# Two of seven layer-1 groups as three high/low passes instead of one fp32 product

### What is the reference?

```python
x = x0                                     # (1024, 40, 16), gathered from 40 tables
for k in (k0, k1, k2):                     # k0: 128x40x40, k1 and k2: 128x128x40
    x = einsum('bhd,bmd,ohm->bod', x, x0, k)
    outputs.append(sum(x, axis=-1))
h = concatenate([*outputs, dense_ctx])     # 384 + 16
h = relu(h @ W_top1 + b_top1); h = relu(h @ W_top2 + b_top2)
y = h @ W_top3
```

### What was edited?

From the fifth quad on (quads 4 to 31), groups 0 and 1 of layer 1 are computed as three float32r passes (high by high, low weights by high rows, high weights by low rows). ScalarE copies the first pair product (120x1024) to `rows_high`, rounded; VectorE subtracts it from the product in place, which leaves the low part. Both operands of that subtraction lie in SBUF. The weights are split once, in block 4. The pair products of an ordinary quad move from slots -20, -13, -6, 2 to -20, -10, -4, 3. The other five groups stay fp32.

```diff
+SPLIT_FROM, SPLIT_GROUPS = 4, PAIRS[0][1]
...
-FRONT = {"first": (-24,), "pair": (-20, -13, -6, 2), "layer1": (1, 3, 5, 7, 8, 10, 11), "scalars": (17,),
-         "ec": (17,), "x1_high": (12,), "x1_low": (13,), "z1": (14,)}
+FRONT = {"first": (-24,), "pair": (-20, -10, -4, 3), "layer1": (1, 3, 5, 7, 8, 10, 11), "scalars": (17,),
+         "ec": (17,), "x1_high": (12,), "x1_low": (13,), "z1": (14,), "rows_high": (-16,), "rows_low": (-7,)}
-FRONT_OF_4 = {**FRONT, "first": (-17,), "pair": (-15, -11, -6, 2)}
+FRONT_OF_4 = {**FRONT, "first": (-17,), "pair": (-15, -11, -6, 2), "rows_high": (-12,), "rows_low": (-9,)}
...
-    for _v in range(1, len(UNITS)):
+    for _v in range(SPLIT_FROM + 1 if _name.startswith("rows") else 1, len(UNITS)):
...
-        rotated_even = sb("rotated0", [P, GROUPS + 1, QC])
+        rotated_even, rotated_low = shared("rotated0", [P, GROUPS + 1, QC])
+        rows_low = [rotated_low, rotated_late]
+        rows_high = sb("rows_high", [GP, SPLIT_GROUPS, QC], F32R)
+        k0h = sb("k0h", [GP, SPLIT_GROUPS, P], F32R)
+        k0l = sb("k0l", [GP, SPLIT_GROUPS, P], F32R)
...
+        k0h_ready, k0l_ready, rows_high_ready, rows_low_ready = (
+            sem("k0h_ready"), sem("k0l_ready"), sem("rows_high_ready"), sem("rows_low_ready"))
...
+                if n >= SPLIT_FROM and g < SPLIT_GROUPS:
+                    pe.wait_ge(k0l_ready, 1)
+                    pe.wait_ge(rows_low_ready, n - SPLIT_FROM + 1)
+                    nc.tensor.matmul(x1_ps[:], k0h[:, g, :], rows_high[:, g, :], start=(g == 0), stop=False)
+                    nc.tensor.matmul(x1_ps[:], k0l[:, g, :], rows_high[:, g, :], start=False, stop=False)
+                    nc.tensor.matmul(x1_ps[:], k0h[:, g, :], rows_low[n % 2][0:GP, g, :], start=False, stop=False)\
+                        .then_inc(l1_step, 1)
+                    return
...
+            def take_rows(v):
+                n, at, cols = UNITS[v]
+                act.wait_ge(pair_ready, len(PAIRS) * v + 1)
+                act.wait_ge(l1_step, GROUPS * (v - 1) + SPLIT_GROUPS)
+                nc.scalar.copy(rows_high[:], rotated[n % 2][0:GP, 0:SPLIT_GROUPS, :]).then_inc(rows_high_ready, 1)
...
+                        elif name == "rows_high":
+                            take_rows(v)
+                    if (b, u) == (4, 0):
+                        act.wait_ge(k0_ready, 1)
+                        nc.scalar.copy(k0h[:], k0s[:, 0:SPLIT_GROUPS, :]).then_inc(k0h_ready, 1)
...
+            def take_rows(v):
+                n, at, cols = UNITS[v]
+                dve.wait_ge(rows_high_ready, n - SPLIT_FROM + 1)
+                nc.vector.tensor_tensor(rows_low[n % 2][0:GP, 0:SPLIT_GROUPS, :], rotated[n % 2][0:GP, 0:SPLIT_GROUPS, :],
+                                        rows_high[:].bitcast(F32), ALU.subtract).then_inc(rows_low_ready, 1)
...
+                        elif name == "rows_low":
+                            take_rows(v)
+                    if (b, u) == (4, 4):
+                        dve.wait_ge(k0h_ready, 1)
+                        nc.vector.tensor_tensor(k0l[:], k0s[:, 0:SPLIT_GROUPS, :], k0h[:].bitcast(F32), ALU.subtract)\
+                            .then_inc(k0l_ready, 1)
```

### Where does the old version spend its time?

How to read it: one execution, slowest core, us unless ns; L and a number is a source line. 1 busy time by engine, 2 the same in 40 slices (tenths; PEclk the granted TensorE clock), 3 DMA queues, 4 the chain that set the end, 5 groups by cost and what they waited for, 6 DMA issues and landing times.

```text
span 1299.3 us, 20745 instructions
## 1 busy us (share of the span) xinstructions
PE 1259.5 (97%) x5498; PEld 939.3 (72%) x5498; DVE 1014.6 (78%) x2940; ACT 869.1 (67%) x2839; POOL 970.1 (75%) x842
## 2 busy tenths in 40 slices
PE   2999999999999999999999999999999999999978
PEld 1676777777787777777787777777777777877766
DVE  4888888888758888888847888888856888678843
ACT  4666777777547777777747777777745777577832
POOL 7878898888758888888847888888856888655700
PEclk9999999999999999999999999999999999999989
DMA  6423632222321222333321333332213332220100
GB/s 177 100 66 85 171 71 47 50 63 66 70 69 32 52 63 67 70 70 70 70 54 18 70 71 70 70 67 66 50 31 69 71 68 55 41 49 3 45 1 1
DMA packets 130175, 81.17 MB, mean 62 GB/s; under 512 B 91192, under 2 KB 98872, under 8 KB 129929
## 3 DMA queue, kind: packets, MB, share of 16 engines
q1 hardware_dynamic: 119666, 77.08, 24.6%
q0 software_dynamic: 10240, 2.64, 2.8%
q10 hardware_dynamic: 150, 0.12, 0.0%
HBM read 73.23 MB, written 3.94 MB: 59 GB/s over the span
## 4 chain that ended last, share of the span: by engine, by line
PE 90%; POOL 3%; DVE 2%; DMA 2%; issue 1%; ACT 1%; SPq 0%; POOLq 0%; ACTq 0%; DVEq 0%
PE x_ps L505 14%; PE y_dve L526 11%; PE y_dve L527 11%; PE y_act L526 11%; PE y_dve L528 10%; PE y_act L527 10%; PE y_act L528 10%; PE g_ps L557 6%; PE g_ps L543 3%; POOL e L428 2%; POOL partial L468 1%; DVE partial L771 1%; DMA rotated<-e_rows 1%; PE x_ps L543 1%; DVE x L783 1%
## 5 line engine op out<-in xcount | busy, mean ns | idle before, releaser
L648 ACT ACTIVATE scaled<-y_act,ec 128x128 f32<-128x128 f32 x2556 | 731.9, 372 | 368.1 <-PE y_act L528 367.1
L771 DVE SCALAR_TENSOR_TENSOR partial<-y_dve,ec,partial 128x128 f32<-128x128 f32 x2544 | 699.2, 339 | 226.2 <-PE y_dve L528 207.4
L468 POOL TENSOR_TENSOR partial<-partial,scaled 128x512 f32<-128x512 f32 x383 | 495.7, 1294 | 99.3 <-ACT scaled L648 72.7
L428 POOL DMA_INDIRECT e<-in_table,ids_all x320 | 306.6, 958 | 56.4 <-issue 23.3
L526 PE MATMUL y_dve<-k1h,x1h 128*128 128x512 f32 x641 | 324.3, 506 | 1.2 <-DVE x1l L744 1.0
L526 PE MATMUL y_act<-k1h,x1h 128*128 128x512 f32 x639 | 282.4, 442 | 1.2 <-issue 1.2
L527 PE MATMUL y_dve<-k1l,x1h 128*128 128x512 f32 x641 | 251.3, 392 | 0.0
L528 PE MATMUL y_dve<-k1h,x1l 128*128 128x512 f32 x641 | 250.2, 390 | 0.0
L527 PE MATMUL y_act<-k1l,x1h 128*128 128x512 f32 x639 | 249.8, 391 | 0.0
L528 PE MATMUL y_act<-k1h,x1l 128*128 128x512 f32 x639 | 249.1, 390 | 0.0
L468 POOL TENSOR_TENSOR partial<-scaled 128x512 f32<-128x512 f32 x128 | 165.7, 1294 | 109.3 <-ACT scaled L648 101.6
(11 more groups left out here) (137 smaller groups left out, 638.0 us busy)
## 6 DMA issues: line engine op xcount, KB each, us to landing
rotated<-e_rows SPq DMA_DIRECT2D x93, 560.0 KB
rotated<-e_rows SPq DMA_DIRECT2D x93, 80.0 KB
e<-in_table,ids_all POOLq DMA_INDIRECT x320, 6.4
ebd<-ec SPq DMA_DIRECT2D x256, 10.0 KB
G<-in_k_t SPq DMA_DIRECT2D x5, 512.0 KB, 5.5
k<-in_k_t SPq DMA_DIRECT2D x1, 2560.0 KB, 16.2
e_rows<-e SPq DMA_DIRECT2D x31, 80.0 KB, 2.4
e_rows<-e SPq DMA_DIRECT2D x31, 40.0 KB, 2.8
```

Of the source, the lines that this page charges most:

```text
L428: pool.indirect_dma_start(e[n % 3][:, g * D:(g + 1) * D], None, table, bass.IndirectOffsetOnAxis(ap=ids_all[:, n, g:g + 1], axis=0))\
L468: nc.gpsimd.tensor_tensor(into, first, scaled[:, i % RING, :], ALU.add).then_inc(sum_step, 1)
L648: ins = nc.scalar.activation(scaled[:, i % RING, k * P:(k + 1) * P], y_act[i % YA][:, k * P:(k + 1) * P], ACT.Copy, scale=ec[n % 4][:, j, ...
L771: nc.vector.scalar_tensor_tensor(out=into, in0=y_dve[i % YD][:, k * P:(k + 1) * P], scalar=ec[n % 4][:, j, m:m + 1], in1=into if c else su ...
```

### How fast was the old version?

| | |
|---|---|
| profiled execution | 1300.99 us, span 1299.3 us, granted clock 0.996 |
| TensorE matmul busy | 1259.5 us (97%), 90% of the chain that ended last |
| VectorE, ScalarE, GpSimd busy | 1014.6 (78%), 869.1 (67%), 970.1 us (75%) |
| chunk work of VectorE (L771) | 2544 of 339 ns mean, which overlap |
| sums of GpSimd (L468) | 383 + 128 of 1294 ns |
| pair products (L739) | 132, mean 1048 ns |
| fp32 products of layer 1 (L505) | 462 records, two for one product, mean 583 ns |

### What happened to the run time?

The kernel needs nearly the same time, 0.33% more.

The changed kernel takes 1306.14 us (median of 9 runs, 1305.08 to 1313.85) against 1302.5 us before (9 runs on the same chip); the ratio is 1.0033, with a 95% interval of 1.0017 to 1.0049. It became a little slower.

A forecast was written before the change was run, and what follows sets the result against it. TensorE was taken to bound the kernel ahead of layer 1: 9.5 us saved by three passes, less some 2.5 us of waits for VectorE, leaves about 7 us, so 1296.5 us, with a range of 1289 to 1314 us.

The forecast's parts named there:

- TensorE sets the pace: Ahead of a quad's layer 1 TensorE is always busy; three passes for each of 56 fp32 products save 9.5 us.
- The subtraction takes 1.14 us like a pair product: On VectorE, each quad's added 120x1024 subtraction was sized by the pair product of that size, some 1.14 us.
- the three banks just suffice: With pair products moved, y_dve's three banks just suffice; TensorE waits about 0.1 us a quad at slot 0, some 2.5 us in all.
- ScalarE's copy was counted as free: A 120x1024 copy added on ScalarE for each quad; the forecast named it but gave it no time.
- The way to the other side: VectorE's subtraction, both operands in SBUF, waits half a GpSimd sum: 0.65 us a quad, 18 us, near 1314 us; chance 0.3.

### Why was the forecast wrong?

The kernel became slower by 0.33% (1306.14 against 1302.5 us) where 1296.5 us was forecast. **The main cause is the low-part subtraction on VectorE: it reads both operands from SBUF, and in 23 of 28 quads it starts in the midst of a GpSimd sum and so takes some 1.56 us instead of 1.21, in a stretch where VectorE has no idle time and TensorE waits for it.** With one operand of it read from PSUM, and nothing else altered, it took 1.22 us beside the same sums, a quad took 35.53 instead of 35.86 us, and the kernel 1299.31 us: faster than before.

The account of one plain quad (one in which TensorE does no layer 3), from one quad's first layer-1 product to the next one's, in us. Each row is a run that differs from the row above it in that step; the two runs without the subtraction read the high rows again in the third pass. All are means of the 23 plain quads after the split begins; 22 of these hold a meeting, which costs some 0.35 each.

| step | quad | step's part |
|---|---|---|
| before | 35.66 | |
| pair products moved | 35.61 | -0.05 |
| two fp32 products as three passes each | 35.23 | -0.38 |
| ScalarE's copy of the high rows | 35.34 | +0.11 |
| subtraction, one operand in PSUM | 35.53 | +0.19 |
| subtraction, both operands in SBUF | 35.86 | +0.33 |

- *TensorE sets the pace, and a product falls from 0.86 to 0.69 us, 9.5 us in all.* Right. The passes start 0.23 us apart, and with neither copy nor subtraction in the later quads (the copy in the fifth quad only) the kernel took 1291.7 us, some 10 us less than before.
- *The subtraction takes 1.14 us like a pair product, and with the moved slots the three banks just suffice, so that TensorE waits 0.1 us a quad.* This is the step that failed. The order and the lateness of VectorE were followed nearly rightly: with an instruction of 1.13 us from start to start (one operand in PSUM) a quad grew by 0.19 us, of which some 0.12 stand at the chunk where 0.1 was forecast. But the subtraction was sized by an instruction that has one operand in PSUM. With both in SBUF it took 1.48 us from start to start, and as nothing in VectorE's chain is idle there, the quad grew by another 0.33 us: 0.52 us together, against the 0.1 assumed. Of these, 0.46 stand in one place of the trace, at the one chunk before layer 1 where TensorE waits for VectorE.
- *ScalarE's copy was counted as free.* Mis-sized too: it takes 1.07 us between two chunks, a pass into y_act then follows after 0.32 us instead of 0.23, and without the copy a quad is 0.11 us shorter.
- *The way to the other side (the subtraction waits for half a sum of GpSimd, 0.65 us a quad, 1314 us, chance 0.3).* This mechanism is what happened, at half the size. The forecast took a random meeting; the trace shows a fixed one. In 22 plain quads the subtraction starts 0.82 to 0.84 us into the same sum, so the same 0.35 us is lost each time, and not half of a sum. In the last quad it came just as the sum ended: it took 1.21 us, and the quad 35.47 us, although the sum behind it was lengthened to 2.13 us.
- *Where room was left, the forecast held.* In the four quads with layer 3, where TensorE has extra work and VectorE does not, a quad became 0.34 to 0.37 us shorter, as the passes alone give: the copy and the subtraction's own work cost under 0.04 us there. In these the subtraction met no sum, so whether their room would have hidden a meeting too is not shown.

The sum of the steps is +0.20 us for a plain quad, where the forecast was -0.24 (0.34 saved, 0.1 waited). Of the 0.44 us between them the meeting is 0.33, the copy 0.11 and the subtraction's own work 0.09; the passes and the moved pair products gave 0.09 more than forecast. In the trace the 23 of them bring 4.7 us, the four with layer 3 give back 1.4, and the way from the fourth quad's layer 1 to the fifth's, the first that is split, takes 0.8 more (36.33 against 35.54 us; 36.12 with one operand in PSUM, 35.69 without the subtraction): 4.1 us. From the fourth quad's first layer-1 product (115.80 before, 115.62 after) to the last quad's (1177.42 and 1181.31) the trace has 4.1 us.

The Trainium skill, page "SBUF — State Buffer", section "Who interferes with whom", says that a VectorE instruction with two SBUF inputs contends with a GpSimd instruction that reads SBUF, and, in the section "Summary: rules for kernel authors", that the second of the two to issue blocks until the first finishes. The trace agrees with the first: 1.56 against 1.21 us, and the second of the two sums 2.10 against 1.29 us (both sums 3.53 instead of 2.73). It fits the second as well: a sum that starts at 630.96 us and takes 1.29 is over at 632.25, and the subtraction that started during it ends 1.1 us later, at 633.34; and a subtraction that started at 1177.52 us, as a sum ended, took 1.21 us while the sum behind it took 2.13. That the second stands still until the other is done is read from these lengths; no row shows it as a wait.

### What carries over to other kernels?

Before work is moved off the bounding engine, look at the engine that gets it in that very stretch: VectorE's 78% over the span was 15.00 of 15 us there, and some 0.35 us added to one of its instructions came back whole in the quad. Size an added instruction by one with the same operand places, not only the same shape; one operand in PSUM kept it free of GpSimd here. And read the loss from the distance of starts in the repeating unit: TensorE's busy share stayed at 97%, and the idle time of TensorE's y_dve passes that the page of the profile puts down to VectorE is 5.5 us over the run, though some 0.46 us were lost in each of 22 quads; the chain showed it, with VectorE at 24% instead of 2%.

### What was not expected of the hardware?

A meeting of two engines can lock in phase where a kernel repeats: of 28 subtractions 22 took 1.54 to 1.57 us, one 1.45 and five, which did not start in the midst of a sum, 1.21. Both sides pay: VectorE 0.35 us, GpSimd 0.8 us of a pair of sums; GpSimd's part cost nothing that shows. GpSimd's side need not be a sum: behind the first subtraction it was the issue of an indirect DMA (L437, the row fetch), which took 1.77 us at 147.08 us, and 0.96 at the same place with one operand of the subtraction in PSUM. The pass behind the one that waited for its bank also came late: after 0.34 us instead of 0.23, so a wait of 0.35 us cost 0.46. The same 0.34 us follow the first pass behind the gram products, before the change too (629.90 to 630.24 us); why is not shown by any run.
